# Thirty tiny loads on the load and store queue of a sign convolution

**Profile.** One profiled execution on the slowest core, in us unless ns is written; L12 is line 12 of the kernel. 1 busy time (PEld: TensorE's weight loads), 2 busy tenths in 40 slices (PEclk: granted clock), 3 DMA queues, 4 the chain that ended last, 5 costly groups with the idle time before them and its releaser, 6 DMA issues.

```text
span 128.5 us, 1662 instructions; the slowest of 8 cores (125.5 to 128.5 us)
## 1 busy us (share of the span) xinstructions
PE 63.1 (49%) x626; PEld 39.3 (31%) x626; DVE 74.1 (58%) x102; ACT 65.2 (51%) x80; POOL 13.9 (11%) x34
## 2 busy tenths in 40 slices
PE   0001010111011011069699989999999999990000
PEld 0001010111011011043345846666666666650000
DVE  0004134155045135434769999999999999995000
ACT  3004124044044134434799999999999995000000
POOL 3000000000000000000023432331332231000000
PEclk9999999999999999999999999999999999999555
DMA  3999999999999999998003679989999999999950
GB/s 80 321 246 318 298 298 352 352 310 352 352 333 356 321 337 341 350 331 291 19 3 129 268 310 391 348 329 390 363 348 357 331 359 363 345 360 354 351 186 23
DMA packets 9799, 38.11 MB, mean 297 GB/s; under 512 B 1088, under 2 KB 2112, under 8 KB 8512
## 3 DMA queue, kind: packets, MB, share of 16 engines
q1 hardware_dynamic: 9792, 38.02, 86.2%
HBM read 19.14 MB, written 18.87 MB: 296 GB/s over the span
## 4 chain that ended last, share of the span: by engine, by line
DMA 33%; DVE 30%; SPq 13%; PE 9%; ACT 3%; issue 3%; DVEq 0%; ACTq 0%
DMA image<-x_pieces 33%; DVE image L183 25%; SPq L142 13%; PE psum L272 9%; DVE win_b L173 2%; ACT psum L194 2%; DVE win_a L169 2%; ACT win_b L209 1%; DVEq L61 0%; SPq L144 0%; PE psum L247 0%; DVE win_a L171 0%; ACT scaled_totals L199 0%; ACTq L192 0%
## 5 line engine op out<-in xcount | busy, mean ns | idle before, releaser
L272 PE MATMUL psum<-win_a,sign_weights 128*64 128x384 fp8e4 x288 | 48.8, 328 | 1.0 <-DVE win_b L173 0.8
L272 PE MATMUL psum<-win_b,sign_weights 128*64 128x384 fp8e4 x288 | 48.8, 328 | 0.0
L156 DVE TENSOR_REDUCE sums<-image 128x1 f32<-128x1536 f32 (+3 forms) x16 | 21.6, 1353 | 41.2 <-DMA image<-x_pieces 41.1
L183 DVE TENSOR_TENSOR image<-psum,image 128x768 f32<-128x768 f32 (+1 forms) x50 | 43.5, 904 | 0.2 <-PE psum L272 0.2
L194 ACT ACTIVATE psum<-image 128x1536 f32<-128x1536 f32 (+3 forms) x16 | 18.1, 1134 | 41.1 <-DMA image<-x_pieces 40.9
L209 ACT ACTIVATE win_b<-image,minus_mean 128x1536 fp8e4<-128x1536 f32 (+2 forms) x26 | 37.5, 1469 | 0.0
L272 PEld LDWEIGHTS psum<-win_a,sign_weights 128*64 128x64 bf16 x288 | 29.5, 109 | 19.1 <-DVE win_b L173 6.4
L243 PE MATMUL psum<-sums,group_matrix 128*128 128x2 f32 x26 | 7.3, 351 | 50.9 <-DVE sums L156 50.9
L272 PEld LDWEIGHTS psum<-win_b,sign_weights 128*64 128x64 bf16 x288 | 29.5, 109 | 0.0
L243 PEld LDWEIGHTS psum<-sums,group_matrix 128*128 128x128 f32 x26 | 6.3, 302 | 53.3 <-DVE sums L156 41.8
L225 POOL COPY win_a<-win_b 32x384 int32<-32x384 int32 (+2 forms) x25 | 12.5, 502 | 93.0 <-ACT win_b L209 93.0
(11 more groups left out here) (12 smaller groups left out, 2.4 us busy)
## 6 DMA issues: line engine op xcount, KB each, us to landing
out_pieces<-image SPq DMA_DIRECT2D x46, 384.0 KB, 4.8
image<-x_pieces SPq DMA_DIRECT2D x10, 1536.0 KB, 28.2
image<-x_pieces SPq DMA_DIRECT2D x3, 768.0 KB, 44.3
out_pieces<-image SPq DMA_DIRECT2D x4, 192.0 KB, 4.8
image<-x_pieces SPq DMA_DIRECT2D x1, 384.0 KB, 38.8
image<-x_pieces SPq DMA_DIRECT2D x2, 192.0 KB, 33.4
raw_weights<-weights SPq DMA_DIRECT2D x1, 192.0 KB, 31.7
group_matrix<-same_group SPq DMA_DIRECT2D x1, 64.0 KB, 8.5
```

The lines of the kernel that those rows point to most:

```text
L156: nc.vector.tensor_reduce(sums[:, j, 0:1], image[:, halves(j)[0]], AX.X, ALU.add).then_inc(dve_summed, 1)
L183: nc.vector.tensor_tensor(in_blocks[:, first:end], psum[:, bank:bank + end - first, 0:W], in_blocks[:, first:end], ALU.add).then_inc(added, 1)
L272: done = nc.tensor.matmul(psum[tile * TILE:(tile + 1) * TILE, k % BANKS, 0:W], sign_weights[:, at:at + TILE], window[:, start:start + W], ...
```

**Timings so far.**

| what | us |
| --- | --- |
| timed runs, median | 132.62 |
| profiled execution, first to last instruction (span) | 128.5 |
| spans of the eight cores | 125.5 to 128.5 |
| SyncE's last wait, for the stores | 9.9 |

**Reference program.**

```python
def reference(x, L0_conv_W):
    ...
    def _gn(v, G=16, eps=1e-5):
        ...
        m = jnp.mean(g, axis=(2, 3, 4), keepdims=True)
        s = jnp.var(g, axis=(2, 3, 4), keepdims=True)
        return ((g - m) / jnp.sqrt(s + eps)).reshape(v.shape)
    ...
    x = x + _L0_conv_ref(_gn(x), L0_conv_W)
    return x
```

**Modification.** A new tile `marks` takes fifteen loads of the first two weights of m partitions, m from 2 to 16, behind the load of the weights, and fifteen more behind the last store. Each of the thirty has a semaphore of its own. SyncE waits for all thirty at its end, behind the wait for the stores. Nothing reads the tile.

```diff
+MARKS = range(2, 17)
...
+        marks = sbuf("marks", [16, 2 * len(MARKS), 2], F32)
...
+        load_marked = [sem(f"load_marked_{m}") for m in MARKS]
+        store_marked = [sem(f"store_marked_{m}") for m in MARKS]
...
             sp.dma_start(raw_weights[:], weights).then_inc(weights_in, 16)
+            for i, m in enumerate(MARKS):
+                sp.dma_start(marks[0:m, i], weights[0:m, 0:2]).then_inc(load_marked[i], 16)
             for g, (first, end) in enumerate(steps):
                 sp.wait_ge(added, g + 1)
                 sp.dma_start(packed(out, first, end), image[:, first * W:end * W]).then_inc(stored, 16)
+            for i, m in enumerate(MARKS):
+                sp.dma_start(marks[0:m, len(MARKS) + i], weights[0:m, 0:2]).then_inc(store_marked[i], 16)
             sp.wait_ge(stored, 16 * len(STEPS))
+            for i in range(len(MARKS)):
+                sp.wait_ge(load_marked[i], 16)
+                sp.wait_ge(store_marked[i], 16)
```

**Outcome.** The edit cost 2.2% of the run time.

The kernel after took 135.27 us in the median of four runs (134.41 to 135.86), the kernel before 132.57 us beside it. The ratio is 1.0225 with a 95% interval of 1.0165 to 1.0284, so the change costs 2.2 to 3.8 us. Some executions of a kernel are over 1.5% longer than its fastest: a time given here is the median of all executions, a ratio compares the others alone, and the profiles with the loads behind the weights alone, with fifteen loads on 16 partitions and with one load of fifteen pieces are of such longer ones.

A forecast was written before the change was run, and what follows sets the result against it. Two transfer streams were taken to bound the kernel: the image load up to 60.5 us and the drain of the last stores to the end. Sum: 132.6 before + 1.2 waits + 0.4 small loads = 134.2 us, range 132.6 to 136.2.

The forecast's parts named there:

- The loads behind the weights are free: SyncE's queue before the first store: fifteen load issues take about 7 us inside a 23 us gap and should cost nothing.
- The 60.5 us by which the forecast had the image loaded: Load phase: image load bounds the kernel up to 60.5 us, and the image still lands when it did.
- The loads behind the last store are issued while the stores still land: Kernel end: fifteen issues at 0.33 to 0.44 us are done by about 124 us; stores land until about 128 us.
- What each transfer engine does for its small loads: Behind each engine's last store: at most fifteen tiny pieces with semaphore counts, estimated 0 to 1 us, 0.4 in the sum.
- Thirty waits: On SyncE behind the wait for the stores: most find their semaphore up, about 0.04 us each, 1.2 us.
- The rival, small loads run one after another on the engine that takes part in all, 5 us: Behind the stores: some 0.35 us a load, adding 5 us, about 138 us; slower by over 2% had chance 0.20.

**Why the prediction came close, and where its sum was wrong.**

The main cause: a transfer engine closes its loads one after another, 0.15 to 0.20 us each, where closing means that the count landed by which SyncE knows a load to be complete. On the engine that ends last this row of closings begins only when its last store has landed. With the change the last of the small loads landed 2.25 us behind the last store on the slowest core (129.905 to 132.155 us), twelve loads at 0.187 us. The fifteen loads behind the last store, alone, cost 1.9 to 3.6 us (ratio 1.0206), as much as the whole change (1.0225, interval 1.0165 to 1.0284); the fifteen behind the weights, alone, cost nothing that can be measured (1.0012, interval 0.9954 to 1.0071). Together with the 0.08 us by which the exit behind the last landing grew, the profiled core explains 2.3 us; the measured cost is 2.2 to 3.8 us, so up to 1.5 us may have another source, which no run shows.

The forecast was 134.2 us, with a range of 132.6 to 136.2 us; measured were 135.27 us. It gave 0.78 to a time within 2% of the kernel before and 0.20 to one slower by more; the interval of 1.65% to 2.84% lies on both sides of that line and settles neither. Point by point:

- **The loads behind the weights are free.** Right, with a wrong size on the way: their issue was put at 7 us and took 11.9 us, the longest of them 2.9 us. The pause before the first store was long enough for both: the last of them landed at 66.1 us, the first store went out at 68.2 us. The 60.5 us by which the forecast had the image loaded were the landing of an earlier piece; in the profile of the kernel before the last piece landed at 62.4 us and the weights at 62.9 us, which changes nothing in the sum.
- **The loads behind the last store are issued while the stores still land.** Right: in the profile of the change they were issued by 124.3 us, and the last store landed at 129.9 us.
- **What each transfer engine does for its small loads was put at 0 to 1 us, 0.4 us in the sum.** This is the term that was mis-sized: 2.25 us on the slowest core. The estimate went by how little is moved, and for that alone it would hold: one load of fifteen such pieces on each of 16 partitions landed 0.17 to 0.19 us behind the last store and left the time where it was (ratio 0.9968, interval 0.9904 to 1.0033). Fifteen loads of one piece each landed 2.55 to 2.85 us behind it, on all eight cores. What was missed is a price for each load, about the same with one piece of 8 bytes a partition as with fifteen.
- **Thirty waits were put at 0.04 us each, 1.2 us in the sum.** Wrong: they cost no more than 0.08 us. The span ended 0.39 us behind the last landing before and 0.47 us with the change. The forecast had them behind the wait for the stores, one after another; in the traces they stand ahead of it. With the loads behind the weights alone, all fifteen ran at 120.4 to 120.8 us and the wait for the stores, 10.3 us, came after them. With the whole change, one instruction holds two waits, and they ran between 130.9 and 132.2 us, in the time between one small load's landing and the next. With one semaphore and one wait for all fifteen loads behind the last store the time was the same, 135.28 us against 135.21 us.
- **The rival, small loads run one after another on the engine that takes part in all, 5 us.** Its mechanism is the one that the runs show, at half its price a load. It is no term of a fixed size either: it depends on which engine is late and how many of the loads it has. With all fifteen on 4 partitions, two cores had them landed 0.76 and 0.22 us before the last store, another 2.59 us after it, and the time rose by 0.2 to 1.5 us.

So the sum came within 1.1 us by two errors that partly cancelled: 1.2 us for waits that cost nearly nothing, and 0.4 us for a row of closings that took 2.25 us. That these two lie on opposite sides is luck.

The Trainium skill, page "DMA: Bandwidth & Descriptors", section "Why a DMA increments its semaphore by 16 and not by 1", says that the last thing each engine does for a transfer is a strongly ordered write of its count, which lands only after that engine's data. The trace of the change agrees as far as it goes: the late engine's counts landed behind its last store's, in the order of issue, the last of them 2.6 us after its packet had started at 129.553 us. It adds the price of 0.15 to 0.20 us for each in a row. The same page, section "Anatomy of one DMA — SWDGE (gpsimd) path", calls the bubble of that write tiny, about one cycle, and puts most of a transfer's fixed cost down to the confirmation that its data have landed. Here SyncE issues the loads, on another path, and small loads in a row land 0.15 to 0.20 us apart. Whether that time goes into the count itself or into confirming the data ahead of it no run separates.

What stays open besides: fifteen loads on 16 partitions raised the whole time by 1.0 to 2.6 us and fifteen on 2 to 16 partitions by 1.9 to 3.6 us, though the tail of the first, 2.55 to 2.85 us, was the longest. The two ranges overlap, and they are from two chips. And the one load of fifteen pieces read different weights, where fifteen loads all read the same two; no run shows whether that has a part in the price.

**What to carry to other kernels.**

Behind the last store, count transfers and not bytes when they are as small as here (8 bytes a partition): each load on the late transfer engine added about 0.19 us to the end, while fifteen pieces put into one load added that only once. Small loads that were issued into a pause of the queue and landed in it, as those behind the weights, cost nothing that could be measured, and so did waits that were over before the last transfer landed. To read such a tail, compare the landing of the last store with that of what was queued behind it, core by core; a busy share of 0.00 of the transfer engines doesn't mean that their transfers have landed.

**What the runs showed of the hardware that was not expected.**

- In the last 2.1 us of the profile after, the transfer engines moved nothing (a share of 0.00), and the kernel still waited for landings: packets that started within 0.14 us had their counts land over 2 us.
- The landing times show which engines are late: on four cores the load on 5 partitions landed 1.9 to 4.2 us behind the one on 4, while all later steps were 0.18 to 0.19 us. With all fifteen loads on 4 partitions a late engine was among those four on some cores, so it isn't the same one in every execution.
- Behind the last store an issue of a small load took SyncE 0.26 us on 3 partitions and 0.39 us on 16, on the slowest core with the change; behind the weights, with the image still landing, the fifteen took 0.29 to 2.93 us each.
